# The decay projections first in the loop of an attention and expert kernel, and a start that waits for its own loads

### What does this kernel compute?

```python
def cond(x, w):     # W_base, b_base, As, Bs
    h = jnp.einsum('btc,erc->bter', x, As)
    return jnp.einsum('btc,oc->bto', x, W_base) + b_base + jnp.einsum('bter,eor,be->bto', h, Bs, w) * (32.0 / 16)

def attn(x):        # 16 heads of 16
    q, k, v = x @ q_w.T, x @ k_w.T, x @ v_w.T
    lc = jax.nn.sigmoid(jnp.tanh(x @ cs_w1.T + cs_b1) @ cs_w2.T + cs_b2)
    lam = jnp.clip(jax.nn.sigmoid(decay_params) * (1.0 + 0.2 * lc[..., None]), 0.0, 0.9995)
    # scan over t: state = state * lam + k v^T ; y = q state
    return y @ o_w.T

def cond2(x, y):
    w_bot = jnp.einsum('bg,got->bot', y, weight * mask[None])
    return jnp.einsum('bnt,bot->bno', x, w_bot) + bias

def ffn(x):
    h = layernorm(x)
    x = x + softmax_attention(h @ Wq, h @ Wk, h @ Wv) @ Wo
    m = layernorm(x)
    # top-2 of softmax(m @ Wg), gelu(m @ W1[e] + b1[e]) @ W2[e] + b2[e], weighted sum
    return x + moe_out

x = x + attn(cond(x, cond_8))
x = x + ffn(cond2(x, cond_8))
```

### What was edited?

In the loop, on TensorE: `context_projection` goes ahead of `conditioned_lora`, `mixed` ahead of `decay_first`, and `values` is cut into its two token tiles, with `decay_second` between them. On ScalarE `keep_decay_second` goes ahead of `keep_decay_values`. On VectorE `output_rows` goes from behind the decayed queries to behind `keep_z`, and the two memsets of `v_pair` go from inside the first trip to ahead of it. At the start: five loads have a semaphore of their own, `early_in`; TensorE waits for these alone before the products of group 0's conditioned input, and for the rest of the loads and the set-up before `decay_first(0)`. The semaphores are set to their start by TensorE and ScalarE, half of them each, and no longer by SyncE. VectorE does `keep_lora(0)` ahead of its set-up, and the spread of the conditions behind the masks.

```diff
--- before.py
+++ after.py
@@ -249,7 +249,7 @@
         x_keep = sxt[:, 0, :, :].rearrange("p q t -> p (q t)").bitcast(F32).rearrange("p (c t) -> p c t", c=CH)
         ys = sb("ys", [P, YB, D])
 
-        names = ("first_in weights_in masked_in c2_masked cond_spread pairs_cleared v_ones prep_ready prep_kept wz_in xt_in consts_made mask_done derived setup_steps decay_steps ffn_steps route_steps table_steps high_rows ticks "
+        names = ("early_in first_in weights_in masked_in c2_masked cond_spread pairs_cleared v_ones prep_ready prep_kept wz_in xt_in consts_made mask_done derived setup_steps decay_steps ffn_steps route_steps table_steps high_rows ticks "
                  "lora_ready lora_kept y0_ready y0_kept cs1_ready cs1_kept cs2_ready lc_kept lam_made v_ready v_kept "
                  "k_ready k_kept q_ready q_kept s_ready s_kept y_ready y_kept o_ready x1t_kept "
                  "x1_ready x1_kept z_ready z_kept var1_made rstd1_made hn1_made var2_made rstd2_made hn2_made ht_ready ht_kept "
@@ -285,14 +285,16 @@
 
         block = ctx.enter_context(nc.Block())
 
+        early_loads = [
+            (lora_a_s, lora_a), (cond_er, cond_er_in), (w_base_s, w_base), (lora_b_s, lora_b), (b_base_s, b_base)]
         first_loads = [
-            (lora_a_s, lora_a), (cond_er, cond_er_in), (ident, ident_in), (w_base_s, w_base), (lora_b_s, lora_b),
-            (b_base_s, b_base), (decay_s, decay), (cs_b2_s, cs_b2), (cs_b1_s, cs_b1), (cs_w1_s, cs_w1), (wv_s, wv),
+            (ident, ident_in), (decay_s, decay), (cs_b2_s, cs_b2), (cs_b1_s, cs_b1), (cs_w1_s, cs_w1), (wv_s, wv),
             (cs_w2_s, cs_w2), (wk_s, wk), (wq_s, wq)]
         loads = [
             (wo_s, wo), (c2_bias_s, c2_bias.partition_broadcast(P)), (fq_s, fq), (fk_s, fk), (fv_s, fv), (lng[:, 0, :], ln1_g),
             (lng[:, 1, :], ln1_b), (fo_s, fo), (fg_s, fg), (ln2_rows[:, 0, :], ln2_g.partition_broadcast(P)),
             (ln2_rows[:, 1, :], ln2_b.partition_broadcast(P)), (b1_all, fb1), (b2_rows, fb2.partition_broadcast(P))]
+        EARLY_IN = 16 * len(early_loads)
         FIRST_IN, W_IN = 16 * len(first_loads), 16 * len(loads)
 
         def fill_up(queue, experts):
@@ -306,13 +308,12 @@
         @block.sync
         def _(sp):
             sp.dma_start(xt[:, :, :], x_t[:, :, 0:GT]).then_inc(s["xt_in"], 16)
+            for dst, src in early_loads:
+                sp.dma_start(dst[:], src).then_inc(s["early_in"], 16)
             for dst, src in first_loads:
                 sp.dma_start(dst[:], src).then_inc(s["first_in"], 16)
             sp.dma_start(c2_w_s[:, :, :], c2_w).then_inc(s["masked_in"], 16)
             sp.dma_start(c2_mask_s[:, :, :], c2_mask).then_inc(s["masked_in"], 16)
-            for n in names:
-                if n not in software:
-                    sp.sem_inc(s[n], START)
             for dst, src in loads:
                 sp.dma_start(dst[:], src).then_inc(s["weights_in"], 16)
             sp.wait_ge(s["consts_made"], START + CONSTS)
@@ -579,10 +580,10 @@
             def wait(name, v):
                 pe.wait_ge(s[name], START + v)
 
-            wait("first_in", FIRST_IN)
-            wait("consts_made", CONSTS)
-            wait("derived", 1)
-            wait("mask_done", 6)
+            for n in names[0::2]:
+                if n not in software:
+                    pe.sem_inc(s[n], START)
+            wait("early_in", EARLY_IN)
 
             def project(o, w, x):
 
@@ -633,8 +634,11 @@
                     last = mm(bank[2][0:DC, 0:GT], cs_w1_s[:, c, :], y0t[:, c, :], c == 0, c == CH - 1)
                 last.then_inc(s["cs1_ready"], 1)
 
-            def values(i):
-                project_tokens(bank[3], wv_s, y0t).then_inc(s["v_ready"], 1)
+            def values(i, t):
+                for c in range(CH):
+                    last = mm(bank[3][:, t * D:(t + 1) * D], y0t[:, c, t * P:(t + 1) * P], wv_s[:, c, :], c == 0, c == CH - 1)
+                if t == NT - 1:
+                    last.then_inc(s["v_ready"], 1)
 
             def decay_second(i):
 
@@ -817,15 +821,16 @@
                     context_to_features(g)
                 if begin:
                     conditioned(i, 1)
-                    conditioned_lora(i)
                 if finish:
                     context_projection(g)
                 if begin:
+                    conditioned_lora(i)
+                mixed(h)
+                if begin:
                     decay_first(i)
-                mixed(h)
-                if begin:
-                    values(i)
+                    values(i, 0)
                     decay_second(i)
+                    values(i, 1)
                 if finish:
                     second_norm(g)
                 if begin:
@@ -861,9 +866,14 @@
             conditioned(0, 0)
             conditioned(0, 1)
             conditioned_lora(0)
+            wait("first_in", FIRST_IN)
+            wait("consts_made", CONSTS)
+            wait("derived", 1)
+            wait("mask_done", 6)
             decay_first(0)
-            values(0)
+            values(0, 0)
             decay_second(0)
+            values(0, 1)
             keys(0)
             queries(0)
             wait("cond_spread", 1)
@@ -966,6 +976,10 @@
                 act.wait_ge(s[name], START + v)
 
             A = nc.scalar.activation
+            for n in names[1::2]:
+                if n not in software:
+                    act.sem_inc(s[n], START)
+            wait("early_in", EARLY_IN)
             wait("first_in", FIRST_IN)
 
             A(base_t[:, :], decay_s[:, :], ACT.Tanh, scale=0.5).then_inc(s["derived"], 1)
@@ -1106,8 +1120,8 @@
                 if begin:
                     keep_y0(i)
                     keep_decay_first(i)
+                    keep_decay_second(i)
                     keep_decay_values(i)
-                    keep_decay_second(i)
                 if not finish:
                     wait("v_ones", 2)
                 if finish:
@@ -1135,8 +1149,8 @@
 
             keep_y0(0)
             keep_decay_first(0)
+            keep_decay_second(0)
             keep_decay_values(0)
-            keep_decay_second(0)
             keep_x(0)
             keep_sequence_weights(0)
             keep_y(0)
@@ -1202,8 +1216,17 @@
 
                 V.tensor_copy(tick_s[:, 0:1], tick_s[:, 1:2])
 
+            def keep_lora(i):
+                wait("lora_ready", i + 1)
+                wait("y0_ready", i)
+                V.scalar_tensor_tensor(out=lora_h[:, :].rearrange("p (b t) -> p b t", t=T), in0=bank[0][:, 0:GT].rearrange("p (b t) -> p b t", t=T),
+                                       scalar=LORA_SCALE, in1=cond_er[:, bass.ds(i * GB, GB)].unsqueeze(2).to_broadcast([P, GB, T]),
+                                       op0=ALU.mult, op1=ALU.mult).then_inc(s["lora_kept"], 1)
+
             V.memset(tick_s[:, :], 0.0)
             wait("consts_made", CONSTS)
+            wait("early_in", EARLY_IN)
+            keep_lora(0)
             wait("first_in", FIRST_IN)
             V.memset(region0[:, :], 0.0)
             V.memset(pool_tick[:, :], 0.0)
@@ -1235,22 +1258,15 @@
             V.tensor_reduce(par_mask[:, 1:2], ident[:, :].rearrange("p (q a f) -> p q a f", a=2, f=DH)[:, :, 1, :], mybir.AxisListType.XY, ALU.add).then_inc(s["mask_done"], 1)
             V.tensor_scalar(half_b2[:], cs_b2_s[:], 0.5, None, ALU.mult).then_inc(s["mask_done"], 1)
             step(V.tensor_reduce(own_row[:, :], ident[:, :].rearrange("p (g o) -> p o g", o=OB), AX_X, ALU.add))
+            wait("derived", 1)
+            step(V.tensor_scalar(base_t[:, :], base_t[:, :], 0.5, 0.5, ALU.mult, ALU.add))
+
+            V.tensor_scalar(base_11[:, :], base_t[:, :], 1.1, None, ALU.mult)
+            V.tensor_scalar(base_01[:, :], base_t[:, :], 0.1, None, ALU.mult).then_inc(s["mask_done"], 1)
             V.tensor_tensor(cond_block[:, :, :], cond_er[:, :].unsqueeze(2).to_broadcast([P, B, OB]),
                             own_row[:, :].unsqueeze(1).to_broadcast([P, B, OB]), ALU.mult).then_inc(s["cond_spread"], 1)
-            wait("derived", 1)
-            step(V.tensor_scalar(base_t[:, :], base_t[:, :], 0.5, 0.5, ALU.mult, ALU.add))
-
-            V.tensor_scalar(base_11[:, :], base_t[:, :], 1.1, None, ALU.mult)
-            V.tensor_scalar(base_01[:, :], base_t[:, :], 0.1, None, ALU.mult).then_inc(s["mask_done"], 1)
             wait("mask_done", 6)
 
-
-            def keep_lora(i):
-                wait("lora_ready", i + 1)
-                wait("y0_ready", i)
-                V.scalar_tensor_tensor(out=lora_h[:, :].rearrange("p (b t) -> p b t", t=T), in0=bank[0][:, 0:GT].rearrange("p (b t) -> p b t", t=T),
-                                       scalar=LORA_SCALE, in1=cond_er[:, bass.ds(i * GB, GB)].unsqueeze(2).to_broadcast([P, GB, T]),
-                                       op0=ALU.mult, op1=ALU.mult).then_inc(s["lora_kept"], 1)
 
             def decays(i):
 
@@ -1462,6 +1478,8 @@
                     wait("prep_out2", 2 * 16)
```

(28 more changed lines are left out.)

### What did one profiled run look like?

One profiled execution on the slowest core, in us unless ns is written; L12 is line 12 of the kernel. 1 busy time (PEld: TensorE's weight loads), 2 busy tenths in 40 slices (PEclk: granted clock), 3 DMA queues, 4 the chain that ended last, 5 costly groups with the idle time before them and its releaser, 6 DMA issues.

```text
span 1166.4 us, 31274 instructions
## 1 busy us (share of the span) xinstructions
PE 1030.6 (88%) x10600; PEld 860.5 (74%) x10617; DVE 700.2 (60%) x1780; ACT 447.9 (38%) x940; POOL 350.0 (30%) x377
## 2 busy tenths in 40 slices
PE   3898799999999999999999976089999999999985
PEld 2787677777777777777777754078888888888874
DVE  1301477777777778777787755445555555555543
ACT  1364444444444444444445423032233223332231
POOL 3200113234223423242323323312333333333322
PEclk9899899989999899899998977589999999999998
DMA  8497033314331333134322347636433333333321
GB/s 294 145 314 263 11 127 128 119 44 144 136 121 42 136 136 127 53 118 144 117 80 92 136 182 290 217 88 156 61 55 51 52 46 52 55 49 42 39 39 20
DMA packets 104522, 131.72 MB, mean 113 GB/s; under 512 B 56640, under 2 KB 93696, under 8 KB 96928
## 3 DMA queue, kind: packets, MB, share of 16 engines
q1 hardware_dynamic: 85552, 107.63, 28.6%
q0 software_dynamic: 13488, 18.27, 9.3%
q10 hardware_dynamic: 5440, 5.28, 1.4%
HBM read 63.39 MB, written 58.44 MB: 104 GB/s over the span
## 4 chain that ended last, share of the span: by engine, by line
PE 41%; issue 31%; POOL 13%; DMA 5%; DVE 3%; another core or an unknown queue 3%; ACT 1%; SPq 1%; POOLq 0%; ACTq 0%; DVEq 0%
PE bank L577 41%; POOL rows_by_expert L524 5%; DMA rows_by_expert<-rows,pos_u 4%; POOL shift L502 4%; POOL rows L515 1%; POOL rows L513 1%; POOL rstd L507 1%; DVE w_all L1274 1%; DMA rows_by_expert<-pad_row 1%; DVE w_all L1294 0%; DVE w_all L1268 0%; SPq L407 0%; SPq L303 0%; DVE hid_s L1569 0%
## 5 line engine op out<-in xcount | busy, mean ns | idle before, releaser
L577 PE MATMUL bank<-w_all 32*128 32x64 f32 (+5 forms) x6016 | 466.1, 289 | 63.4 <-DVE w_all L1289 22.3
L577 PEld LDWEIGHTS bank<-w_all 32*128 32x128 f32 (+4 forms) x6016 | 367.8, 166 | 143.9 <-issue 71.5
L577 PE MATMUL bank<-sxt,w_all 128*128 128x256 f16 (+1 forms) x1872 | 202.4, 265 | 31.3 <-DMA sxt<-rows_by_expert 30.8
L1169 ACT ACTIVATE stage<-bank,b_all 128x256 f32<-128x256 f32 (+1 forms) x312 | 124.9, 452 | 258.0 <-PE bank L577 257.3
L577 PEld LDWEIGHTS bank<-sxt,w_all 128*128 x1872 | 173.6, 98 | 55.8 <-issue 33.3
L577 PE MATMUL bank<-w_all,hid_s 128*128 x1704 | 192.5, 273 | 6.4 <-DVE hid_s L1569 5.0
L577 PEld LDWEIGHTS bank<-w_all,hid_s 128*128 128x128 f16 x1704 | 165.2, 98 | 28.8 <-issue 9.5
L563 POOL DMA_INDIRECT out<-ys,tails x71 | 115.4, 1626 | 31.9 <-issue 28.7
L1567 DVE CAST hid_s<-stage 128x512 f16<-128x512 f32 (+1 forms) x156 | 63.7, 409 | 81.6 <-ACT stage L1169 77.4
L502 POOL TENSOR_TENSOR shift<-row_max,diag_ones 128x512 bf16<-128x512 f32 x64 | 65.4, 1044 | 150.3 <-DVE row_max L1342 112.0
L1569 DVE TENSOR_TENSOR hid_s<-stage,hid_s 128x512 f16<-128x512 f32 (+1 forms) x156 | 100.7, 646 | 5.4
(11 more groups left out here) (175 smaller groups left out, 987.3 us busy)
## 6 DMA issues: line engine op xcount, KB each, us to landing
stage<-fw SPq DMA_DIRECT2D x16, 1024.0 KB, 6.8
z_weights<-w_all SPq DMA_DIRECT2D x8, 2048.0 KB, 8.5
w_all<-z_weights SPq DMA_DIRECT2D x16, 1024.0 KB, 6.5
w_split<-hid_s SPq DMA_DIRECT2D x16, 1024.0 KB, 4.9
w_all<-w_split SPq DMA_DIRECT2D x8, 2048.0 KB, 7.9
w_all<-x_t SPq DMA_DIRECT2D x16, 256.0 KB, 2.9
out<-acc ACTq DMA_DIRECT2D x16, 256.0 KB, 2.1
sxt<-rows_by_expert SPq DMA_TRANSPOSE x156
```

Of the source, the lines that this page charges most:

```text
L577: return nc.tensor.matmul(o, l, r, start=first, stop=last, skip_group_check=True)
L1169: last = A(hid[:, f, 0:n_rows], bank[n][:, (f % 2) * TB:(f % 2) * TB + n_rows], ACT.Gelu_apprx_tanh, scale=1.0 / W_SCALE, bias=b1_all[:, b ...
```

### What were the times without the change?

| what | value |
|---|---|
| time, median of 3 runs | 1167.76 us (1166.12 to 1170.42) |
| the profiled execution | 1168.15 us, span 1166.4 us |
| TensorE busy | 1030.6 us (88%) |
| VectorE busy | 700.2 us (60%) |
| ScalarE busy | 447.9 us (38%) |
| GpSimd busy | 350.0 us (30%) |
| mean granted TensorE clock | 0.937 |

### Did it help?

New time over old: 0.956, so faster.

The changed kernel takes 1116.81 us (median; 1115.26 to 1119.17) against 1167.7 us for the kernel before (median of four); the ratio is 0.956, with a 95% interval of 0.953 to 0.958. The forecast was 1137 us, with 1125 as the lower bound: the direction was right, and the gain of 51 us was well above the forecast 31 us.

A forecast was written before the change was run, and what follows sets the result against it. The prediction took TensorE to bound the kernel where the change acts, waiting for decays in the attention loop. It summed 18 + 7.5 + 5.4 = 31 us off 1167.76, so 1137 us, between 1125 and 1151.

The forecast's parts named there:

- filled waits may help the clock a little: TensorE's waits, once filled with work, might raise its granted clock slightly; no size in us was given.
- The decays 1.3 us earlier: Attention loop: key and query decays come 1.3 us earlier for TensorE in each of 14 trips, saving 18 us.
- The strongest way to the other side: Loop: TensorE, waits filled, granted 0.90 not 0.96; 16 groups lose 6%, 35 us, giving 1172 us; slower had chance 0.02.
- The memset that held the first pipelined group: First pipelined group: moving the memset ahead removes TensorE's 7.96 us wait; scores still wait for decays, so 7.5 us saved.
- The new start, 5.4 us: Start: TensorE's first product at about 7.5 us, not 17.03; first sequence weights end about 33.5 us, not 38.9, saving 5.4 us.

### Why was the prediction wrong?

The forecast was 1137 us (1125 to 1151); 1116.8 us were measured. The direction was right. The sum had three terms: 18 us for the loop's wait, 7.5 us for the memset in the first pipelined group and 5.4 us for the start. All three places gained. The step that failed is what the wait in the loop costs: the sum priced it at its own length. The prediction did say that filled waits may help the clock a little, but gave this no microseconds, and it was the largest term.

**The main cause, in numbers.** In the attention loop TensorE waited once per trip, 1.58 us in twelve of 13 trips, for the key and query decays. The new order, with the second decay product ahead of half of the value product, and ScalarE's tanh ahead of its copies, cut this to about 0.3 us. This removed not only the wait, but also what the wait brought: in ten of 13 trips of the kernel before the granted clock fell from 1.00 to 0.50, 0.9 to 2.8 us after TensorE had resumed, for up to 6.8 us, and these trips took 37.9 to 39.4 us against 36.57 us at full clock. After the change twelve of 13 trips ran at 1.00, and eleven of them took 35.3 to 35.4 us. Of the 37.6 us that the 13 trips lost, 13 x 1.22 = 15.9 us are the wait, and 21.7 us the clock. With the new order alone the kernel took 1130.0 us (ratio 0.9645), about 41 us less. That the wait brings the fall was shown from both sides: putting a wait of 1.63 us back into the changed kernel, with every product left in its new place, brought the 38 and 39.4 us trips back and cost 43 us; filling the wait of the old kernel with three useless products per trip made it 20 us faster, at 1.00 in twelve of 13 trips.

The granted 0.50 is 1.2 GHz and 1.00 is 2.4 GHz. The Trainium skill, "TensorE: Matmul & The Clock Gate", Part 1 (the HAM clock gate), has these two as the idle and the busy state of the clock gate, and says that it is activity that releases the throttle. The trace agrees: in the short stretches that lay within a slow phase the clock stood at 0.50, and the 0.91 and 0.96 of a whole trip are mixtures of the two; and the extra products, activity in a gap, kept it at 1.00 (13 of 13 trips with six products, twelve of 13 with three).

**The decays 1.3 us earlier, 14 x 1.3 = 18 us: right as far as it went.** Between two undisturbed trips the gain is 1.22 us. But these 1.3 us were counted as all that a trip gains, while the mean trip lost 2.89 us: the other 1.67 us are the clock, the term that the sum had at nothing.

**The strongest way to the other side: the wrong sign.** It said that with the waits filled TensorE might be granted 0.90 in place of 0.96, and lose 35 us. It read the clock as something that a heavier load brings down. Both runs with extra products show the reverse here: more work in the gap raised the clock. The hint was in the rows it quoted: the stretch with 0.90 (120 to 160 us) begins in the 7.96 us in which TensorE waited, and the 0.96 belonged to a trip with a wait. A look at the trips one by one, with lengths of 36.6 and 39.3 us at 1.00 and 0.91, would have given the size of the term, if the wait was taken as its cause: 38.33 - 36.57 = 1.76 us per trip, 23 us in 13 trips, and 31 + 23 = 54 us for the sum.

**The memset that held the first pipelined group, 7.5 us: somewhat too high.** Moved alone, it gave 6.2 us (ratio 0.9947, 0.9927 to 0.9967), and 5.0 us between the two profiled spans. The 7.5 us were the wait of 7.96 us less a little for the decays; in the trace with the memsets moved alone TensorE waited 2.86 us for these decays. With the new order that wait was 1.52 us, and the stretch from the start of this group to the second trip's scan lost 10.4 us, part of it the clock, which was 0.84 from 97 to 130 us before and 1.00 after.

**The new start, 5.4 us: too high.** Alone it gave 3.4 us (ratio 0.9971, 0.9954 to 0.9989), and in the changed kernel the weight matrices of the sequences ended 3.3 us earlier. The first product came at 9.71 us and not at 7.5, and VectorE's set-up of the decays ended at 16.1 us and not at 15.4. The mask landed at about the same time as before, as the forecast had it, but then two engines met. The scan that makes group 0's decays, and its neighbours on VectorE, moved up to where GpSimd multiplies the mask. The timeline of VectorE in the kernel before:

```profile
31.75 0.18 DVE L1266 COPY w_all<-w_all 128x16 f32<-128x16 f32 x1
...
32.12 1.22 DVE L1268 TENSOR_TENSOR_SCAN w_all<-w_all 128x512 f32<-128x512 f32 x1
...
33.61 0.43 DVE L1271 TENSOR_TENSOR w_all<-w_all 128x256 f32<-128x256 f32 x1
```

And in the kernel after:

```profile
22.98 2.21 DVE L1282 COPY w_all<-w_all 128x16 f32<-128x16 f32 x1
...
25.39 3.16 DVE L1284 TENSOR_TENSOR_SCAN w_all<-w_all 128x512 f32<-128x512 f32 x1
...
28.82 2.16 DVE L1287 TENSOR_TENSOR w_all<-w_all 128x256 f32<-128x256 f32 x1
```

The same three instructions take 7.53 us in place of 1.83 us, and the masking itself 10.52 us in place of 9.27 us, so that it ended at 33.2 us and not at 31.4. The last of the first sequence weights on TensorE therefore ended at 35.2 us, where the forecast had 33.5 us, and the decays of group 0, ready at 36.4 us, kept TensorE another 1.31 us. The Trainium skill, "SBUF — State Buffer", section "Who interferes with whom", says that VectorE and GpSimd share a pair of ports, and that, when VectorE's instruction needs it too, the one that issues first holds it to its end while the other blocks. The trace agrees with it in size: the three are longer by 1.7 to 2.0 us each, which is less than one of GpSimd's multiplications (2.35 us before). That they collided is read from the times; no run took one of the two away.

### What carries over to other kernels?

Cut a loop trip by trip before a wait on TensorE is priced: equal work in trips of different length, at different granted clocks, shows that there may be a second price beside the wait itself, and here it was the larger one (1.7 us per trip against 1.2 us). If the wait is its cause, which a run with the wait filled or put back can show, a filled wait gives the distance to the shortest trip plus the wait, and not the wait alone. If the work that fills a gap cannot be found, even useless products that fit into it may pay (20 us here), as long as they end before the gap does; a product too long costs its excess (0.95 us per trip here).

### What did the hardware show beyond that?

A wait of 1.58 us does not always bring the clock down: three of 13 trips with the same wait stayed at 1.00, and in the runs with short waits up to three of 13 trips still had less than 1.00. A wait of 1.52 us in the first pipelined group of the changed kernel left it at 1.00 too. Which trips fall, and at which moment behind the wait, was not tested: with the memsets moved alone the waits in the 13 trips were the same, 20.0 us in all, and one trip stayed at 1.00 in place of three. The wait of 0.55 us for the masked scores stands in every trip of the changed kernel, as it did before, and twelve of 13 of these trips ran at a granted 1.00.

VectorE's small copy of 128x16 elements took 2.21 us beside GpSimd's multiplications of 128x1024 elements, twelve times its usual 0.18 us: in a start-up, work that is moved earlier can land beside another engine's work and take longer there.
